# Gates by tanh, a dummy root ahead of the root's wait and a dummy Gelu behind it, in a graph layer with routed experts

## The chip, the cores and the metric

The kernel runs on one core of one Trainium2 chip. The metric is the device time of one execution in microseconds (us), as the median over the runs. The core's engines are TensorE (PE, with its weight loads as PEld), VectorE (DVE), ScalarE (ACT), GpSimd (POOL) and SyncE (SP); they run their own instruction streams and meet in semaphores.

## What is computed

The reference is one layer over 6250 nodes of 256 features: a layer norm, a graph aggregation over 200000 edges, a linear-attention mixer, and a mixture of experts. Cut to what matters here:

```python
xn = _layernorm(x)
x = x + gnn(xn, edges) + mix(xn)        # gnn: relu(mean @ W_l.T + b_l + xn @ W_r.T) @ W_ln.T + xn, relu
                                        # mix: gelu(ret @ w1 + b1) @ w2 + b2 + xn
h = _layernorm(x)                       # one root per row: (x - mu) / sqrt(var + eps)
shared = gelu(h @ W1s + b1s) @ W2s + b2s
rw = softmax(h @ Wr)                    # 8 experts
topw, topi = top_k(rw, 2)
topw = topw / sum(topw)                 # two gates per row that add up to 1
out = x + shared + sum over the two experts e of gate_e * (gelu(h @ W1p[e] + b1p[e]) @ W2p[e] + b2p[e])
```

The two gates depend on the difference of the two largest logits only. With d = second largest minus largest, the gates are 1/(1+exp(d)) and exp(d)/(1+exp(d)); the same two numbers are 0.5 - 0.5 tanh(d/2) and 0.5 + 0.5 tanh(d/2).

## The kernel before, in words

Nodes lie in 49 tiles of 128. Edges are sorted by target and cut into 66 iterations of 4 groups of 768 edges. POOL fetches the source rows of each group with 6 indirect DMAs (`gather_edges`, L709), DVE builds one-hot windows, and TensorE sums them (`window_sums` L1728, `place` L1765). POOL's gather of a group waits until TensorE has summed the group three places before it, so POOL runs at most three groups ahead.

The first 7 iterations also take the attention sums. Every later iteration carries at most one *step*, and each engine holds a `Plan` that says which parts run in it. There are 48 node steps in the loops: `first` makes node tile p (mean, gnn, mix, second layer norm), `second` does the shared expert and the routing of tile q, one behind, and in 40 of them `pair` runs 256 gathered rows through one routed expert. After the last node step come 24 `single` expert units (4 to a step), and at the very end the last tile goes through all experts by itself. Parts are wrapped in `plan.during(...)`, a compare and a branch on each engine; a step ends with `plan.after()` and the loop's branch.

The order is written out by hand and is the same in every step. On TensorE (`node`): group 0 of the edges, `pair_up` 0 to 3 (L1954), `transpose_xf` (L1768, waits for the normed tile), `pair_up` 4 and 5, `pair_down` 0 and 1 (L1965, each waits for a Gelu of the pair), `logits` (L1885), `pair_up` 6 and 7, group 1, `pair_down` 2 to 7, `shared_up` 0 to 3 (L1921), group 2, the transposes of the next tile, `shared_up` 4 to 7, `shared_down` (L1927), `sage` (L1894, L1896), `mix_hidden` (L1904), group 3, `gnn` (L1911), `mix` (L1916), `pair_rows` (L1768).

On ScalarE (`node`): a dummy Gelu (L934), `pair` (8 Gelus, L870) with `copy_xf` (L882) in the middle of it, Gelus 0 to 3 of the shared expert (L888), `copy_turned` (L905), Gelus 4 to 7, `hidden` (Relu L910, Gelu L914), `keep_xf` (L899), `exps` (L893), `copy_pair` (L876), and `root` (L920). A function of ScalarE needs its set of tables loaded; the loads (ACT_TABLE_LOAD) aren't written in the kernel, the build puts them in and the profile shows each under the line of the instruction behind it.

On VectorE the end of a step is `gnn_mix` (L1480 to L1484), `shared_out` (L1489, L1492), `normalise` (L1497 to L1506, with the wait for the root between L1502 and L1504), and `payload` (L1466 to L1473), which turns the exponential into the two gates and hands them with the rows to POOL, whose `scatter_slots` (L728) waits for them. `pair_out` (L1375 to L1380) frees the sums of the pair, and `add_pair` (L737) on POOL adds them to the output.

Of the kernel before, what the change touches and what calls it, by code (L numbers as in the profile page):

```python
# [8 lines left out]
ALU = mybir.AluOpType  # L9
ACT = mybir.ActivationFunctionType  # L10
# [5 lines left out]
P = 128  # L16
NODES, D = 6250, 256
# [52 lines left out]
RW = D + 2  # L70
# [131 lines left out]
def gps_layer(nc, x, idx, dst, wl, bl, wr, wln, wkv, bkv, wq, bq, kvg, kvb, w1, b1, w2, b2, wrt,  # L202
# [3 lines left out]
    with ctx:  # L206
        def sb(name, shape, dt=F32):
            return ctx.enter_context(nc.sbuf_tensor(name, shape, dt))
# [4 lines left out]
        def sem(name):  # L213
            return ctx.enter_context(nc.semaphore(name))
# [10 lines left out]
        zero_s = sb("zero_s", [P, D])  # L225
# [79 lines left out]
        xfp_s = sb("xfp_s", [P, TOPK, RW])  # L305
# [28 lines left out]
        eps_s = sb("eps_s", [P, 1])  # L334
# [17 lines left out]
        hm_s = sb("hm_s", [P, NH2])  # L352
        nb_s = sb("nb_s", [P, XCH])
        c_s = sb("c_s", [P, 2])
        warm_s = sb("warm_s", [P, 1])
        rt_s = sb("rt_s", [P, 4, E])
        ri_s = sb("ri_s", [P, E], U32)
        oh_s = sb("oh_s", [P, TOPK, E])
# [3 lines left out]
        rv_s = sb("rv_s", [P, 16])  # L362
# [49 lines left out]
        S = {n: sem(f"s_{n}") for n in names}  # L412
# [386 lines left out]
        def _(act):  # L799
# [58 lines left out]
            plan = Plan(act, first=FIRSTS, second=SECONDS, pair=PAIRING, pick=PICKING)  # L858

            def pair(at, between):  # L860

                act.reg_add(pairs, pairs, 1)
                k = act.snap(pairs, min_val=1, max_val=PAIRS)
                act.wait_ge(S["rb"], k)
                for j in range(KF):
                    if j == at:
                        between()
                    if j % 2 == 0:
                        act.wait_ge(S["dh"], k * KF + j + 2)
                    nc.scalar.activation(hid2_s[:, j, :], h_wide[j], ACT.Gelu,  # L870
                                         bias=b1_h[0][:, j:j + 1]).then_inc(S["dgl"], 1)
# [7 lines left out]
            def copy_xf(q):  # L879
                act.wait_ge(S["txf"], q)  # L880
                act.wait_ge(S["y"], q)
                nc.scalar.activation(xft_s[:, :, :], p_t[:, 0:2, :], ACT.Copy).then_inc(S["xfc"], 1)  # L882

            def gelus(q, *js):
                for j in js:
                    if j % HALF == 0:
                        act.wait_ge(S["h"], q * KF + j + HALF)
                    nc.scalar.activation(hid_s[:, j, :], h_one[j], ACT.Gelu,  # L888
                                         bias=b1s_s[:, j:j + 1]).then_inc(S["gl"], 1)

            def exps(q):
                act.wait_ge(S["mx"], q)
                nc.scalar.activation(rv_s[:, 1:2], rv_s[:, 0:1], ACT.Exp).then_inc(S["ex"], 1)  # L893

            def keep_xf(q):
                act.wait_ge(S["xf"], q)
                act.wait_ge(S["sc"], 32 * q)
                for k in range(TOPK):
                    r = nc.scalar.activation(xfp_s[:, k, 0:D], xf_s[:, :], ACT.Copy)  # L899
                r.then_inc(S["xfp"], 1)  # L900

            def copy_turned(p):
                act.wait_ge(S["tm"], p + 1)
                act.wait_ge(S["mix2"], p + 1)
                nc.scalar.activation(xt_s[:, :, :], p_t[:, :, :], ACT.Copy).then_inc(S["tc"], 1)  # L905

            def hidden(p):
# [7 lines left out]
                                             bias=c1_s[:, j:j + 1])  # L915
                r.then_inc(S["g1"], 1)

            def root(p):
                act.wait_ge(S["ve2"], p + 1)
                nc.scalar.activation(sd_s[:, 0:1], ve_s[:, 0:1], ACT.Sqrt).then_inc(S["sd2"], 1)  # L920

            def copy_xt(s, h):
                act.wait_ge(S["yt"], s + 1)
                nc.scalar.activation(yxt_s[h], p_t[:, 0:KD, :], ACT.Copy).then_inc(S["ytc"], 1)

            def node(it):
                p, q = plan.tile(), plan.behind()

                def behind():
                    with plan.during("second"):  # L930
                        copy_xf(q)

                with plan.during("second"):
                    nc.scalar.activation(warm_s[:, :], zero_s[:, 0:1], ACT.Gelu)  # L934
                with plan.during("pair"):
                    pair(HALF, behind)
                with act.Else():
                    behind()
                with plan.during("second"):
                    gelus(q, 0, 1, 2, 3)  # L940
                with plan.during("first"):
                    copy_turned(p)
                with plan.during("second"):
                    gelus(q, 4, 5, 6, 7)
                with plan.during("first"):
                    hidden(p)
                with plan.during("second"):
                    keep_xf(q)
                if it is not None:
                    word.look_up(it + 1)  # L950
                with plan.during("second"):
                    exps(q)
                with plan.during("pick"):
                    copy_pair()
                with plan.during("first"):
                    root(p)
# [23 lines left out]
                    node(it)  # L980

            act.wait_ge(S["span"], 2)
            word = Word(act, word_s[0:1, 0, :], WIDE * (TOTAL + 1) - 1)
            word.look_up(KI)
            with act.Fori(KI, NI) as it:
# [22 lines left out]
        def _(dve):  # L1008
            V = nc.vector
            own = Own(dve, S["own_dve"], (S["const"], 3))  # L1010
# [317 lines left out]
            plan = Plan(dve, first=FIRSTS, second=SECONDS, pair=PAIRING, pick=PICKING)  # L1328
# [133 lines left out]
            def payload(p):  # L1462

                dve.wait_ge(S["ex"], p + 1)
                own.step(V.tensor_scalar(rv_s[:, 4:5], rv_s[:, 1:2], 1.0, None, ALU.add))  # L1466
                own.step(V.reciprocal(rv_s[:, 5:6], rv_s[:, 4:5]))
                dve.wait_ge(S["sc"], 32 * p)
                V.tensor_copy(posi_s[:, :], rv_s[:, 8:10])
                V.tensor_scalar(xfp_s[:, :, D:D + 1].squeeze(2).bitcast(I32), tcol_s[:, NT:NT + 1].to_broadcast([P, TOPK]),  # L1470
                                tcol_s[:, ds(p * -1 + NT, 1)], None, ALU.add)
                V.tensor_copy(xfp_s[:, 0, D + 1:RW], rv_s[:, 5:6])
                V.tensor_tensor(xfp_s[:, 1, D + 1:RW], rv_s[:, 5:6], rv_s[:, 1:2], ALU.mult  # L1473
                                ).then_inc(S["pay"], 1)

            def gnn_mix(p):
# [206 lines left out]
            normalise(TILES)  # L1683
            choose(NT)
            dve.wait_ge(S["ex"], NT + 1)
            own.step(V.tensor_scalar(rv_s[:, 4:5], rv_s[:, 1:2], 1.0, None, ALU.add))
            own.step(V.reciprocal(rv_s[:, 5:6], rv_s[:, 4:5]))
            own.step(V.tensor_tensor(rv_s[:, 4:5], rv_s[:, 5:6], rv_s[:, 1:2], ALU.mult))
            own.step(V.tensor_scalar(route_s[:, :], oh_s[:, 0, :], rv_s[:, 5:6], None, ALU.mult))
            own.step(V.scalar_tensor_tensor(out=route_s[:, :], in0=oh_s[:, 1, :], scalar=rv_s[:, 4:5], in1=route_s[:, :],  # L1690
                                            op0=ALU.mult, op1=ALU.add))
# [536 lines left out]
```

## Time and profile before

| | us |
|---|---|
| median of 3 runs (2561.5 to 2564.32) | 2562.54 |
| span of the profiled execution, first to last instruction | 3223.2 |
| TensorE busy | 2364.9 |
| VectorE busy | 1123.1 |
| ScalarE busy | 1325.2 |
| GpSimd busy | 1774.7 |

The profiled execution's own time is its span; the page tells no other. It is 661 us longer than the median of the runs. All durations of rows come from that one execution. "Busy" counts an engine's own work, without waits and without branches and register instructions. In the rows, "x" before a number is a count of instructions, "L" a line of the kernel, "<-" in a wait names who ended it, and "remote" or "issue" there means that the profile names no instruction.

### The profile page before, as it was taken

How to read it: one execution, taken by the hardware profiler on the slowest of the kernel's cores; microseconds unless marked ns; L12 is line 12 of the kernel's file. 1: busy time of each engine (PE TensorE's matmuls, PEld its weight loads, DVE VectorE, ACT ScalarE, POOL GpSimd, SP SyncE). 2: the span in 40 equal slices, each digit the busy share in tenths (PEclk: the TensorE clock that was granted, in tenths of full speed). 3: DMA queues.
4: the chain of work that ended last, by engine and by line, in shares of the span. 5: the costliest groups of instructions: out<-in, count | busy, mean ns of one | idle time of the engine just before them, and what ended most of it. 6: DMA issues, size and time to landing. Idle time of an engine off the chain costs nothing. (4 is left out here: it accounts for less than half of the span.)

```text
span 3223.2 us, 61707 instructions
## 1 busy us (share of the span) xinstructions
PE 2364.9 (73%) x13164; PEld 1758.2 (55%) x13165; DVE 1123.1 (35%) x4375; ACT 1325.2 (41%) x2339; POOL 1774.7 (55%) x1786
## 2 busy tenths in 40 slices
PE   1778565656788788788787788877878774358879
PEld 0334344435566566666666666666666552146668
DVE  7444333333333333333333333333333322212221
ACT  3333144434545445445544544544554421112223
POOL 1666455655555555565565565565565566626640
PEclk9888677778999989899998999999899877679999
DMA  7332223333444444444453544444544443377644
GB/s 236 83 86 85 85 83 91 92 90 115 143 136 124 143 129 130 144 144 119 144 146 113 147 143 120 145 144 113 146 145 124 129 146 88 94 222 241 194 131 143
DMA packets 273734, 424.98 MB, mean 132 GB/s; under 512 B 76425, under 2 KB 202185, under 8 KB 272938
## 3 DMA queue, kind: packets, MB, share of 16 engines
q0 software_dynamic: 94880, 231.75, 26.2%
q1 hardware_dynamic: 172058, 183.19, 17.9%
q10 hardware_dynamic: 6384, 6.42, 0.6%
q14 instruction: 383, 3.14, 0.3%
q8 instruction: 29, 0.48, 0.1%
HBM read 380.74 MB, written 40.48 MB: 131 GB/s over the span
## 5 line engine op out<-in xcount | busy, mean ns | idle before, releaser
L709 POOL DMA_INDIRECT region<-xn_d,idx_s x1566 | 1498.7, 957 | 1048.2 <-issue 467.2
L1765 PE MATMUL p_agg<-part_s,placehot 96*128 96x258 f32 x528 | 197.2, 458 | 233.8 <-DVE part_s L1219 174.0
L1728 PE MATMUL p_agg<-region,winhot 128*32 128x258 f32 x3168 | 336.4, 430 | 32.1 <-issue 30.2
L1965 PE MATMUL p_y<-region 128*128 128x256 f32 x1280 | 309.8, 393 | 56.1 <-ACT region L870 44.5
L1154 DVE TENSOR_TENSOR late<-late,p_agg 128x258 f32 x218 | 92.2, 423 | 728.6 <-issue 407.4
L1965 PEld LDWEIGHTS p_y<-region 128*128 128x128 f32 x1280 | 240.0, 193 | 122.8 <-ACT region L870 58.1
L888 ACT ACTIVATE work<-p_h,b1s_s 128x128 f32<-128x128 f32 x384 | 109.5, 368 | 427.6 <-PE p_h L1921 301.2
L1954 PE MATMUL p_h<-wkv_s,region 128*128 128x256 f32 x960 | 255.6, 421 | 37.2 <-issue 23.7
L1921 PE MATMUL p_h<-xft_s,w1s_s 128*128 128x128 f32 x1536 | 216.6, 291 | 52.4 <-issue 52.1
L1927 PE MATMUL p_y<-w2s_s,work 128*128 128x256 f32 x768 | 228.2, 424 | 35.0 <-DVE wkv_s L1380 27.4
L1765 PEld LDWEIGHTS p_agg<-part_s,placehot 96*128 96x128 f32 x528 | 97.0, 212 | 270.4 <-DVE part_s L1219 196.7
L1954 PEld LDWEIGHTS p_h<-wkv_s,region 128*128 128x128 f32 x960 | 196.8, 212 | 86.0 <-issue 57.3
L1921 PEld LDWEIGHTS p_h<-xft_s,w1s_s 128*128 128x128 f32 x1536 | 201.7, 205 | 73.4 <-issue 71.1
L1728 PEld LDWEIGHTS p_agg<-region,winhot 128*32 128x32 f32 x3168 | 120.9, 118 | 202.0 <-issue 159.1
L728 POOL DMA_INDIRECT slot_d<-xfp_s,posi_s x96 | 95.7, 997 | 243.0 <-DVE xfp_s L1473 227.0
L1927 PEld LDWEIGHTS p_y<-w2s_s,work 128*128 128x128 f32 x768 | 156.2, 214 | 64.1 <-issue 41.9
L870 ACT ACTIVATE region<-p_h,b_h 128x256 f32<-128x256 f32 x240 | 96.5, 473 | 167.1 <-remote 86.0
L1147 DVE TENSOR_TENSOR winhot<-row_s,iota_s 128x192 f32<-128x192 f32 (+1 forms) x265 | 95.1, 359 | 179.3 <-issue 171.8
L1219 DVE COPY part_s<-p_agg 96x258 f32<-96x258 f32 x264 | 111.5, 422 | 90.3 <-issue 47.0
L737 POOL DMA_INDIRECT out_rows<-wkv_s,stok_s x80 | 129.5, 1618 | 24.4 <-issue 24.4
L905 ACT ACTIVATE xt_s<-p_t 128x512 f32<-128x512 f32 x49 | 29.3, 597 | 238.3 <-remote 144.7
L888 ACT ACT_TABLE_LOAD x96 | 123.2, 1283 | 2.1 <-issue 0.4
(316 smaller groups left out, 3815.4 us busy)
## 6 DMA issues: line engine op xcount, KB each, us to landing
region<-in_w1p SPq DMA_DIRECT2D x60, 1024.0 KB, 7.9
region<-in_w2p SPq DMA_DIRECT2D x60, 1024.0 KB, 7.2
region<-xn_d,idx_s POOLq DMA_INDIRECT x1566
rows_s<-slot_d SPq DMA_DIRECT2D x40, 258.0 KB
region<-in_x SPq DMA_DIRECT2D x7, 896.0 KB, 12.9
xn_d<-region ACTq DMA_DIRECT2D x7, 896.0 KB, 4.1
rows<-in_x SPq DMA_DIRECT2D x49, 128.0 KB
xnr_s<-xn_d SPq DMA_DIRECT2D x49, 128.0 KB
```

Source lines behind the costliest of these rows:

```text
L709: pool.indirect_dma_start(out=ring[b][:, u, 0:D], out_offset=None, in_=xn_d, in_offset=IND(ap=idx_s[:, b, u:u + 1], axis=0)).then_inc(s_ro ...
L728: pool.indirect_dma_start(out=slot_d, out_offset=IND(ap=posi_s[:, k:k + 1], axis=0), in_=xfp_s[:, k, :], in_offset=None).then_inc(S["sc"], 16)
L737: pool.indirect_dma_start(out=out, out_offset=IND(ap=stok2_s[:, h:h + 1], axis=0), in_=yg2_s[:, h, :], in_offset=None, compute_op=ALU.add) ...
L870: nc.scalar.activation(hid2_s[:, j, :], h_wide[j], ACT.Gelu, bias=b1_h[0][:, j:j + 1]).then_inc(S["dgl"], 1)
L888: nc.scalar.activation(hid_s[:, j, :], h_one[j], ACT.Gelu, bias=b1s_s[:, j:j + 1]).then_inc(S["gl"], 1)
L1219: V.tensor_copy(part_s[0:QW, :], p_win).then_inc(S["part"], 1)
L1728: m = mm(p_win[j * WIN:(j + 1) * WIN, :], winhot[:, b % 2, PARTS[j][r], :], ring[b][:, PARTS[j][r], :], start=r == 0, stop=r == len(PARTS[ ...
L1765: mm(p_place, placehot[0:QW, b % 2, :], part_s[0:QW, :], start=True, stop=True).then_inc(S["placed"], 1)
L1921: m = mm(h_one[j], w1s_s[:, k, j * P:(j + 1) * P], xft_s[:, k, :], start=k == 0, stop=k == KD - 1)
L1927: m = mm(p_y[:, 0, :], hid_s[:, j, :], w2s_s[:, j, :], start=j == 0, stop=j == KF - 1)
L1954: m = mm(h_wide[j], w1p_s[0][:, c, j * P:(j + 1) * P], xgt_s[:, c, :], start=c == 0, stop=c == KD - 1)
L1965: m = mm(p_y[:, h, :], hid2_s[:, j, h * P:(h + 1) * P], w2p_s[0][:, j, :], start=j == 0 and h == 0, stop=j == KF - 1, skip_group_check=True)
```

## The change

The second gate's exponential becomes a Tanh of half its argument, and VectorE makes both gates from it with one instruction each in place of an addition, a reciprocal, a copy and a product. The dummy Gelu at the head of the node step goes. `root` gets a dummy Sqrt ahead of its wait and a dummy Gelu behind its Sqrt, and one more dummy Gelu runs before the loop. By its own words nine of the eleven table loads of a node step go.

```diff
--- before.py
+++ after.py
@@ -352,7 +352,7 @@
         hm_s = sb("hm_s", [P, NH2])
         nb_s = sb("nb_s", [P, XCH])
         c_s = sb("c_s", [P, 2])
-        warm_s = sb("warm_s", [P, 1])
+        warm_s = sb("warm_s", [P, 2])
         rt_s = sb("rt_s", [P, 4, E])
         ri_s = sb("ri_s", [P, E], U32)
         oh_s = sb("oh_s", [P, TOPK, E])
@@ -890,7 +890,7 @@
 
             def exps(q):
                 act.wait_ge(S["mx"], q)
-                nc.scalar.activation(rv_s[:, 1:2], rv_s[:, 0:1], ACT.Exp).then_inc(S["ex"], 1)
+                nc.scalar.activation(rv_s[:, 1:2], rv_s[:, 0:1], ACT.Tanh, scale=0.5).then_inc(S["ex"], 1)
 
             def keep_xf(q):
                 act.wait_ge(S["xf"], q)
@@ -915,9 +915,14 @@
                                              bias=c1_s[:, j:j + 1])
                 r.then_inc(S["g1"], 1)
 
+            def warm_gelu():
+                nc.scalar.activation(warm_s[:, 1:2], zero_s[:, 0:1], ACT.Gelu)
+
             def root(p):
+                nc.scalar.activation(warm_s[:, 0:1], eps_s[:, 0:1], ACT.Sqrt)
                 act.wait_ge(S["ve2"], p + 1)
                 nc.scalar.activation(sd_s[:, 0:1], ve_s[:, 0:1], ACT.Sqrt).then_inc(S["sd2"], 1)
+                warm_gelu()
 
             def copy_xt(s, h):
                 act.wait_ge(S["yt"], s + 1)
@@ -930,8 +935,6 @@
                     with plan.during("second"):
                         copy_xf(q)
 
-                with plan.during("second"):
-                    nc.scalar.activation(warm_s[:, :], zero_s[:, 0:1], ACT.Gelu)
                 with plan.during("pair"):
                     pair(HALF, behind)
                 with act.Else():
@@ -980,6 +983,7 @@
                     node(it)
 
             act.wait_ge(S["span"], 2)
+            warm_gelu()
             word = Word(act, word_s[0:1, 0, :], WIDE * (TOTAL + 1) - 1)
             word.look_up(KI)
             with act.Fori(KI, NI) as it:
@@ -1463,14 +1467,12 @@
 
 
                 dve.wait_ge(S["ex"], p + 1)
-                own.step(V.tensor_scalar(rv_s[:, 4:5], rv_s[:, 1:2], 1.0, None, ALU.add))
-                own.step(V.reciprocal(rv_s[:, 5:6], rv_s[:, 4:5]))
                 dve.wait_ge(S["sc"], 32 * p)
                 V.tensor_copy(posi_s[:, :], rv_s[:, 8:10])
                 V.tensor_scalar(xfp_s[:, :, D:D + 1].squeeze(2).bitcast(I32), tcol_s[:, NT:NT + 1].to_broadcast([P, TOPK]),
                                 tcol_s[:, ds(p * -1 + NT, 1)], None, ALU.add)
-                V.tensor_copy(xfp_s[:, 0, D + 1:RW], rv_s[:, 5:6])
-                V.tensor_tensor(xfp_s[:, 1, D + 1:RW], rv_s[:, 5:6], rv_s[:, 1:2], ALU.mult
+                V.tensor_scalar(xfp_s[:, 0, D + 1:RW], rv_s[:, 1:2], -0.5, 0.5, ALU.mult, ALU.add)
+                V.tensor_scalar(xfp_s[:, 1, D + 1:RW], rv_s[:, 1:2], 0.5, 0.5, ALU.mult, ALU.add
                                 ).then_inc(S["pay"], 1)
 
             def gnn_mix(p):
@@ -1683,9 +1685,8 @@
             normalise(TILES)
             choose(NT)
             dve.wait_ge(S["ex"], NT + 1)
-            own.step(V.tensor_scalar(rv_s[:, 4:5], rv_s[:, 1:2], 1.0, None, ALU.add))
-            own.step(V.reciprocal(rv_s[:, 5:6], rv_s[:, 4:5]))
-            own.step(V.tensor_tensor(rv_s[:, 4:5], rv_s[:, 5:6], rv_s[:, 1:2], ALU.mult))
+            V.tensor_scalar(rv_s[:, 5:6], rv_s[:, 1:2], -0.5, 0.5, ALU.mult, ALU.add)
+            own.step(V.tensor_scalar(rv_s[:, 4:5], rv_s[:, 1:2], 0.5, 0.5, ALU.mult, ALU.add))
             own.step(V.tensor_scalar(route_s[:, :], oh_s[:, 0, :], rv_s[:, 5:6], None, ALU.mult))
             own.step(V.scalar_tensor_tensor(out=route_s[:, :], in0=oh_s[:, 1, :], scalar=rv_s[:, 4:5], in1=route_s[:, :],
                                             op0=ALU.mult, op1=ALU.add))
```

## Rows read from the trace of the kernel before

**Rows 1.** The page: busy times, and three lines of its 40 slices.
```profile
PE 2364.9 (73%) x13164; PEld 1758.2 (55%) x13165; DVE 1123.1 (35%) x4375; ACT 1325.2 (41%) x2339; POOL 1774.7 (55%) x1786
...
PE   1778565656788788788787788877878774358879
...
PEclk9888677778999989899998999999899877679999
DMA  7332223333444444444453544444544443377644
```

**Rows 2.** The waits, PE: who ended them, us in total, times, longest.
```profile
PE p_t L1768 <- DVE rows L1506: 69.0, 33, 5.7
...
PE p_y L1965 <- ACT region L870: 44.5, 28, 2.8
PE p_a L1916 <- ACT act_s L914: 42.1, 29, 3.9
...
PE p_a L1894 <- ACT xt_s L905: 30.0, 19, 3.5
PE p_t L1768 <- DMA late<-slot_d: 28.5, 1, 28.5
```

**Rows 3.** Groups of ScalarE's instructions by line and form.
```profile
L888 ACT ACT_TABLE_LOAD x96 | 123.2, 1283 | 2.1 <-issue 0.4
...
L893 ACT ACT_TABLE_LOAD x49 | 62.9, 1283 | 0.9
```

**Rows 4.** Timeline of ScalarE, the end of one step and the head of the next.
```profile
1841.54 0.60 ACT L876 ACTIVATE wkv_s<-p_t 128x512 f32<-128x512 f32 x1
1842.15 1.28 ACT L920 ACT_TABLE_LOAD   x1
1847.17 0.20 ACT L920 ACTIVATE sd_s<-ve_s 128x1 f32<-128x1 f32 x1 [3.73 <-DVE ve_s L1502]
1848.97 1.28 ACT L934 ACT_TABLE_LOAD   x1 [1.60 <-issue]
1850.26 0.20 ACT L934 ACTIVATE warm_s<-zero_s 128x1 f32<-128x1 f32 x1
1850.47 1.28 ACT L870 ACT_TABLE_LOAD   x1
1851.77 1.57 ACT L870 ACTIVATE region<-p_h,b_h 128x256 f32<-128x256 f32 x4
```

**Rows 5.** Timeline of PE, the first pair_down of another step.
```profile
2037.69 1.89 PE L1954 MATMUL p_a<-wkv_s,region 128*128 128x256 f32 x8
2041.56 2.50 PE L1965 MATMUL p_y<-region 128*128 128x256 f32 x8 [1.98 <-ACT region L870]
```

**Rows 6.** The source view of L870: PE's weight loads that waited for it.
```profile
  PEld p_y L1965: 58.1, 32
```

**Rows 7.** The waits, ScalarE and PE: time idle behind a load, and two smaller waits.
```profile
ACT xt_s L905 <- remote: 144.7, 29, 6.8
...
ACT act_s L914 <- remote: 61.2, 26, 4.5
...
PE p_h L1954 <- ACT wkv_s L876: 13.4, 6, 4.0
...
PE p_c L1885 <- ACT xft_s L882: 22.8, 6, 5.1
```

**Rows 8.** Groups of POOL's instructions by line and form.
```profile
L709 POOL DMA_INDIRECT region<-xn_d,idx_s x1566 | 1498.7, 957 | 1048.2 <-issue 467.2 <-remote 289.6 <-PE p_agg L1728 225.2
L737 POOL DMA_INDIRECT out_rows<-wkv_s,stok_s x80 | 129.5, 1618 | 24.4 <-issue 24.4
L728 POOL DMA_INDIRECT slot_d<-xfp_s,posi_s x96 | 95.7, 997 | 243.0 <-DVE xfp_s L1473 227.0 <-issue 16.0
L746 POOL DMA_INDIRECT out_rows<-late,stok_s x20 | 32.6, 1629 | 6.1 <-issue 6.1
```

**Rows 9.** Timeline of POOL: first gather and the next; last gather and what follows.
```profile
81.46 1.07 POOL L709 DMA_INDIRECT region<-xn_d,idx_s  x1 [55.45 <-PE p_agg L1728]
82.83 1.20 POOL L709 DMA_INDIRECT region<-xn_d,idx_s  x1 [0.30 <-issue]
...
3101.14 1.00 POOL L709 DMA_INDIRECT region<-xn_d,idx_s  x1 [0.30 <-issue]
3102.45 1.63 POOL L746 DMA_INDIRECT out_rows<-late,stok_s  x1 [0.30 <-issue]
```

## The prediction, made blind

> **What bounds the kernel now.** I read the page first. TensorE is busy for 73% of the span, no other engine for more than 55% [rows 1]; from the 11th slice to the 33rd its digit is 7 or 8, so the stretch of pair steps is TensorE's, with small holes. The list of waits says whose fault the holes are [rows 2]: the root's chain on VectorE (69.0 us at L1768), and ScalarE: its pair Gelus (44.5 us at L1965, 28 times), its mixer Gelu (42.1 us at L1916, 29 times), its copy of the turned tile (30.0 us at L1894). Then I read what ScalarE does there. Each table load takes 1283 ns, whichever line it stands under [rows 3], and the next instruction follows within 20 ns: 1842.15 is the end of a copy and the start of a load. Eleven loads a step are 14.1 us of ScalarE, but ScalarE is busy for only 41%, so most of them lie in time in which it waits anyway. What counts is the few behind which TensorE stands.
>
> One thing must be said ahead of the sum. The profiled execution spans 3223.2 us and the median is 2562.5 us. Some of its holes will be smaller in a plain run. I take gains in microseconds from this one execution (3223.2 less the sum) and carry the same number over to the median, with the caution that a hole can't give more than it has.
>
> **The pair's first Gelu (root to L870).** The Sqrt starts at 1847.17. Branches and registers of the step's end follow, and the engine idles 1.60 us, to 1848.97. Then come a load, the dummy Gelu, a second load, and the first pair Gelu at 1851.77, 4.60 us behind the start of the Sqrt [rows 4]. In another step TensorE ends pair_up 5 at 2039.58, and L1965 starts at 2041.56 after 1.98 us of waiting for this Gelu [rows 5]. Afterwards the only load (1.28) and the dummy (0.20) stand directly behind the Sqrt. If the branches run beside them, as they now run while ScalarE is idle, the Gelu starts about 1.80 + 0.3 to 0.5 = 2.1 to 2.3 us behind the Sqrt's start, 2.3 us or more earlier: the whole wait goes. If they run one after the other, it is 0.20 + 1.28 + 0.20 + 1.60 = 3.28, 1.32 us earlier. I take the first, for the sequencer has nothing to wait for in a load: 44.5 us. The low end is 1.32 x 28 = 37, the high end 58.1, the same stall as the weight loads show it [rows 6]. Next to be late there is nothing of ScalarE's: the chain goes on into pair_down.
>
> By the Trainium skill (ScalarE: Activation LUTs, What ACT_TABLE_LOAD costs) a switch costs 1283 ns and a drain of about 1380 ns on top. The first half agrees with the trace; of the drain the trace shows nothing, since 20 ns after a load the next ACTIVATE starts (1850.47 + 1.28 and 1851.77 in [rows 4]). By the page the root-to-Gelu piece would save over 5 us, still capped by the same wait of TensorE.
>
> **Mixer Gelu (L914).** A load lies between Relu and Gelu. But ScalarE then sat idle 61.2 us in 26 of 49 steps before L914, behind its load [rows 7]: there it was hidden. In the other 23 it was worth at most 1.28 each, 29 us; below, 0. I take 8, nearer the low end, since most of the 42.1 us falls into steps of the first kind.
>
> **Copy of the turned tile (L905).** Idle behind the load in at least 29 steps [rows 7]; at most 20 x 1.28 = 26 us, below 0. I take 4.
>
> **Copy of the pair's rows (L876).** Three loads ahead of it go (L899, L893, L876). TensorE waited 13.4 us for it, 6 times [rows 7]. I take 5; bounds 0 and 13.4.
>
> **The steps without a pair (8 of 48).** L1885 waited 22.8 us for L882, 6 times [rows 7]. The 2.3 us from above would give 6 x 2.3 = 14; a wait for VectorE's part comes right behind it, so I take 5, bounds 0 and 14.
>
> **The single units and the last tile.** The load of L967 goes from the head of each of 6 steps, the loads around the last tile too, with some 8 us at most, and 0 at least: 1.
>
> **VectorE's payload.** An addition and a reciprocal with their own waits go, about 0.5 us a step, ahead of POOL's wait for the payload (227.0 us at L728 [rows 8]). No engine but POOL waits for it. It is free as long as POOL has room; if POOL has none, it is part of the second rival. The Tanh stands for the Exp, one for one. The dummy Sqrt adds 0.2 us in front of a wait that ScalarE reaches early (3.73 us in [rows 4]), and the load itself already stood ahead of that wait: 0. If that cover were gone, it would be 0.2 x 49 = 10 us of loss.
>
> Sum on TensorE's chain: 44.5 + 8 + 4 + 5 + 5 + 1 = 67.5 us.
>
> **What gives some of it back.** POOL. Its gathers take 957 ns each and start 0.30 us behind one another [rows 8, 9]. Work without any wait: 1566 x 1.257 = 1968, 96 x 1.297 = 125, 80 x 1.918 = 153, 20 x 1.93 = 39, together 2285 us. The first gather starts at 81.5, and behind the last one lie 3223.2 - 3102.5 = 120.7. That makes 2487 us, so a plain run of 2562.5 leaves POOL at most 75 us of waiting. POOL also waits when the single units open (TensorE itself stands for 28.5 us there [rows 2]); I leave 30 us for such waits that no table load touches. So at most 45 us of the 67.5 can come out: **2562.5 - 45 = 2517.5 us**, and 3178 us in the profiled execution.
>
> **The rivals.**
>
> *POOL is the bound.* If its 1.257 us hold in plain runs and further waits stand (the longest of the opening and those on lists and payload, some 50 to 55 us), only 20 to 25 us of slack exist: 2540 us. For it: the narrow 75 us. Against it: POOL is busy for 55% of the span [rows 1], and its records are rough. Its chance is 0.25.
>
> *All hidden.* Plain steps have the root's chain late by more, and the Gelu isn't what TensorE stands on: 2562 us, within 5. Against it: the wait at L1965 comes in 28 of 40 pair steps and is no accident of one. 0.10.
>
> *The loads don't go, or not all.* Now every branch with an activation has a load of its own. If they are placed anew in each branch whatever ran before, L870 keeps its load, though the dummy's place has changed: 0.20 + 1.28 + 0.20, branches beside, + 1.28, the Gelu 3.3 us behind the Sqrt in place of 4.60, and some 25 us come out: 2538 us. If only the Tanh's set is another than the Gelu's, two loads a step stay, off the pair's first Gelu: 2522 us. Together 0.06. The trace of before agrees with the first, a load in each branch, and can't show the second.
>
> *More than the cap.* POOL is faster in plain runs, and TensorE gives all of its waits for ScalarE: 58 + 20 + 10 + 8 + 10 = 106 us, 2457 us. 0.07.
>
> *Slower.* Pair steps end sooner, so the 1 MB weight loads and the rows of gathers ask for the DMA queues closer together, and gathers land late in front of L1728. With 1.6 us late in each of 40 steps it costs 64, less the 45 won: 2581 us. It decides from 1.1 us a step on. For it: the DMA digit is 4 or 5 in these slices [rows 1]. Against it: gathers run up to three groups ahead. 0.05.
>
> **How the numbers follow.** The forecast's own case (TensorE's waits go, POOL caps them) has 0.47, with 2490 to 2535 as its range. Slower than any change that a measurement can tell (0.2%, 5 us) needs the last rival and half a chance of its kind elsewhere: 0.05. Same: 0.10 and what the POOL rival has of a complete bound, 0.13. Faster: 0.82. The range takes in the forecast's case, the POOL rival and the partial loads, to 2556 above, and below to 2482, the forecast less half of what lies between the cap and 106; 2 in 10 are left out.
>
> **What would show it.** Right: two loads a node step, near 100 in all (49 roots with 2, and a few), all 1283 ns; no ACT_TABLE_LOAD under L870; the first pair Gelu 2.1 to 2.3 us behind the Sqrt; L1965's wait for ScalarE under 10 us; ScalarE's busy time down by about 48 x 9 x 1.28 = 555 us. POOL's wait for the payload stays or shrinks. Wrong: the wait at L1965 gone and the time the same (then POOL, or the root's chain L1768, grew by as much); or loads still under each branch; or L1728 waiting for landings where it didn't. The forecast is wrong above 2550 or below 2490 by its size, and in kind if L1965 still waits.

## The result, and the profile after

| | median, us (lowest to highest) | ratio to before |
|---|---|---|
| before | 2562.62 (2556.20 to 2567.23, 16 runs) | |
| after | 2554.30 (2546.71 to 2558.74, 16 runs) | 0.9972 (0.9963 to 0.9980) |

The change makes the kernel about 8 us faster (5 to 9 us by the interval), where 45 us were forecast. The sign holds and the size doesn't. The range, 2482 to 2556, holds by less than 2 us, in its top part, which stood there for two of the rivals.

The profiled execution on which the prediction rests turned out to be an odd one: it spans 3223.2 us, and no timed run of that kernel, in any comparison here, lies above 2571. So the kernel before was run again as it stands (the first experiment, called "before, again" below); its profiled execution spans 2556.6 us and is the one that after is compared with. Both profiled executions are single ones; after ran once more (last experiment), and where the two of after differ by as much as a reading needs, the text says so. After's spans 2551.9 us, with 2553.87 as its own time.

The page of after: busy times, and the slices of TensorE and GpSimd (answers to [rows 1]).
```profile
PE 2140.8 (84%) x13164; PEld 1654.9 (65%) x13165; DVE 1103.1 (43%) x4278; ACT 768.7 (30%) x1954; POOL 1777.2 (70%) x1786
...
PE   0888666777999999999999999999999956389979
...
POOL 1477577777777777777777777777777777557720
```
The same line of before, again.
```profile
PE 2135.4 (84%) x13164; PEld 1644.3 (64%) x13165; DVE 1118.1 (44%) x4375; ACT 1325.2 (52%) x2339; POOL 1774.4 (69%) x1786
```
ScalarE lost 1325.2 - 768.7 = 556.5 us of work, and the span shrank by 5. GpSimd is 69% and 70% busy, and this number hides the point: each of its records is followed by 0.30 us that count as idle.

After's groups of ScalarE's table loads (answers to [rows 3]), and its Tanh.
```profile
L919 ACT ACT_TABLE_LOAD x50 | 64.2, 1283 | 1.7 <-issue 0.9
...
L922 ACT ACT_TABLE_LOAD x49 | 62.9, 1283 | 2.6 <-issue 1.5
...
L893 ACT ACTIVATE rv_s<-rv_s 128x1 f32<-128x1 f32 x49 | 9.8, 201 | 0.0
...
L803 ACT ACT_TABLE_LOAD x1 | 1.3, 1283 | 0.6 <-PEq L2219 0.6
```
100 loads are left of 536, two a node step. After's timeline of ScalarE, the end of one step and the head of the next (answers to [rows 4]):
```profile
1472.02 1.28 ACT L922 ACT_TABLE_LOAD   x1
1473.31 0.20 ACT L922 ACTIVATE warm_s<-eps_s 128x1 f32<-128x1 f32 x1
1474.13 0.20 ACT L924 ACTIVATE sd_s<-ve_s 128x1 f32<-128x1 f32 x1 [0.62 <-DVE ve_s L1504]
1474.35 1.28 ACT L919 ACT_TABLE_LOAD   x1
1475.65 0.20 ACT L919 ACTIVATE warm_s<-zero_s 128x1 f32<-128x1 f32 x1
1476.15 1.57 ACT L870 ACTIVATE region<-p_h,b_h 128x256 f32<-128x256 f32 x4 [0.30 <-issue]
```
From the Sqrt that counts to the pair's first Gelu it is 1476.15 - 1474.13 = 2.02 us, against 4.60 before. In this step the dummy Sqrt ends 0.62 us ahead of the value that the root waits for, and costs nothing. It isn't so in all: in 19 of the 49 roots of this execution the Sqrt that counts starts 0.2 to 0.3 us behind its value in place of 0.04 (before, again: 8 roots, 0.18 at most), 4.7 us in all. With GpSimd relieved, below, no root is late.

So the edit did all that it says. What TensorE waits for, after (answers to [rows 2]):
```profile
PE p_agg L1766 <- DVE part_s L1223: 103.9, 57, 5.9
PE p_agg L1729 <- DMA region<-xn_d,idx_s: 91.5, 42, 6.6
...
PE p_t L1769 <- DVE rows L1508: 32.9, 10, 3.8
...
PE p_c L1886 <- ACT xft_s L882: 12.8, 10, 1.5
```
And before, again:
```profile
PE p_agg L1728 <- DMA region<-xn_d,idx_s: 74.4, 37, 6.5
PE p_agg L1765 <- DVE part_s L1219: 71.7, 53, 5.0
...
PE p_c L1885 <- ACT xft_s L882: 37.9, 10, 4.0
PE p_t L1768 <- DVE rows L1506: 34.2, 10, 3.8
PE p_y L1965 <- ACT region L870: 34.1, 28, 2.1
...
PE p_a L1894 <- ACT xt_s L905: 2.2, 3, 0.8
...
PE p_a L1916 <- ACT act_s L914: 0.5, 1, 0.5
```
The wait at L1965 for ScalarE, 34.1 us, is gone from the list. The wait for L882 falls by 25.1. But the wait for VectorE's copy of the group's sums grows by 32.2, and that for the gathered rows by 17.1: 59.2 us taken away, 49.3 handed to others. In the second execution of after these two grow by 47.4 and 3.7, so the sum handed on is firm and its division isn't. The last two lines answer two terms of the forecast: an ordinary execution has next to nothing of the 30.0 and 42.1 us that [rows 2] show for L905 and L914.

Who holds the pair steps is seen on GpSimd. Its timeline of after, one stretch within a pair step:
```profile
1484.03 0.95 POOL L709 DMA_INDIRECT region<-xn_d,idx_s  x1 [0.30 <-PE p_agg L1729]
1485.28 1.01 POOL L728 DMA_INDIRECT slot_d<-xfp_s,posi_s  x1 [0.30 <-issue]
...
1487.89 1.62 POOL L737 DMA_INDIRECT out_rows<-wkv_s,stok_s  x1 [0.30 <-issue]
1489.82 1.00 POOL L709 DMA_INDIRECT region<-xn_d,idx_s  x1 [0.30 <-issue]
```
0.30 us is what lies between any two of its indirect DMAs. A wait that is longer than that would be a hole. Now the first gather of iteration 20 and the first of iteration 56, 864 gathers and 36 pair steps apart, before, again:
```profile
756.77 0.99 POOL L709 DMA_INDIRECT region<-xn_d,idx_s  x1 [0.30 <-issue]
...
2077.02 0.98 POOL L709 DMA_INDIRECT region<-xn_d,idx_s  x1 [0.31 <-issue]
```
The same two gathers of after:
```profile
754.64 0.99 POOL L709 DMA_INDIRECT region<-xn_d,idx_s  x1 [0.30 <-issue]
...
2075.62 0.98 POOL L709 DMA_INDIRECT region<-xn_d,idx_s  x1 [0.30 <-issue]
```
1320.25 us before, 1320.98 after. One pair iteration is 36.7 us, and GpSimd's own issue makes 24 x 1.257 + 2 x 1.30 + 2 x 1.92 = 36.6 of it. These 36 steps, half the kernel's time, are GpSimd's, and no table load can touch them.

Outside that stretch I added up all of GpSimd's idle time beyond the usual 0.30, between its first and its last gather: 67.6 us before, again, and 59.8 after.

| stretch (by iteration) | before, again | after | Tanh alone | dummies moved alone |
|---|---|---|---|---|
| 0 to 7 | 21.3 | 21.8 | 22.1 | 22.2 |
| 8 to 19 | 5.4 | 0 | 0 | 2.9 |
| 20 to 59 | 0 | 0 | 0 | 0 |
| 60 to the last gather | 40.9 | 38.0 | 41.2 | 38.4 |

7.8 us of these gaps went, and the median moved by 8.3. (The last two columns are experiments below.) The profiled execution itself gained less, since GpSimd's first gather came 1.0 us later in it and its records were 2.8 us longer in all: the last gather starts 4.0 us sooner. Each column is one execution; the second one of after has 21.4, 0, 0 and 36.6, so differences of 1 or 2 us in the last row mean nothing.

The table says where GpSimd has gaps, not who holds those stretches. For iterations 8 to 19 the list of waits tells more. TensorE's waits in that stretch, before, again:
```profile
PE p_c L1885 <- ACT xft_s L882: 35.0, 9, 4.0
...
PE p_agg L1765 <- DVE part_s L1219: 26.1, 9, 3.8
PE p_y L1965 <- ACT region L870: 5.8, 3, 2.1
```
After:
```profile
PE p_agg L1766 <- DVE part_s L1223: 49.9, 12, 5.9
...
PE p_c L1886 <- ACT xft_s L882: 12.3, 9, 1.5
```
ScalarE's two waits give up 28.5 us, and VectorE's grows by 23.8. So here it is VectorE that takes the gain; the five-gather kernels below show the same.

### The profile page after: what moved, and what is told of

The parts are those of the page before. It is cut to its first block, busy times and chain, and to the rows that moved or that the text cites. A ratio compares the mean times of both kernels' runs of the same rounds, so it can differ in the third digit from the quotient of the medians.

```text
span 2551.9 us, 61074 instructions
## 1 busy us (share of the span) xinstructions
PE 2140.8 (84%) x13164; PEld 1654.9 (65%) x13165; DVE 1103.1 (43%) x4278; ACT 768.7 (30%) x1954; POOL 1777.2 (70%) x1786
## 3 DMA queue, kind: packets, MB, share of 16 engines
q0 software_dynamic: 94880, 231.75, 33.1%
q14 instruction: 382, 3.13, 0.4%
## 4 chain that ended last, share of the span: by engine, by line
PE 41%; issue 20%; POOL 14%; DVE 10%; DMA 6%; DVEq 5%; ACT 1%; SPq 1%; POOLq 1%; ACTq 0%
POOL region L709 10%; PE p_agg L1729 6%; PE p_y L1966 5%; DMA region<-xn_d,idx_s 5%; PE p_h L1922 4%; PE p_y L1928 3%; PE p_h L1955 3%; PE p_agg L1766 3%; PE p_h L2053 3%; POOL out_rows L737 2%; DVEq L171 2%; PE p_a L2084 2%; POOL slot_d L728 2%; PE p_t L1769 1%; PE p_h L2118 1%
## 5 line engine op out<-in xcount | busy, mean ns | idle before, releaser
L1729 PE MATMUL p_agg<-region,winhot 128*32 128x258 f32 x3168 | 317.4, 423 | 101.0 <-DMA region<-xn_d,idx_s 91.5
L1966 PE MATMUL p_y<-region 128*128 128x256 f32 x1280 | 293.5, 382 | 0.0
L1766 PE MATMUL p_agg<-part_s,placehot 96*128 96x258 f32 x528 | 183.9, 431 | 127.5 <-DVE part_s L1223 103.9
L888 ACT ACTIVATE work<-p_h,b1s_s 128x128 f32<-128x128 f32 x384 | 109.8, 368 | 505.4 <-PE p_h L1922 505.4
L1955 PE MATMUL p_h<-wkv_s,region 128*128 128x256 f32 x960 | 229.3, 389 | 1.7 <-issue 1.7
L1928 PE MATMUL p_y<-w2s_s,work 128*128 128x256 f32 x768 | 203.7, 390 | 0.0
L1955 PEld LDWEIGHTS p_h<-wkv_s,region 128*128 128x128 f32 x960 | 177.4, 191 | 40.3 <-issue 19.1
L1922 PE MATMUL p_h<-xft_s,w1s_s 128*128 128x128 f32 x1536 | 200.3, 287 | 0.0
L1766 PEld LDWEIGHTS p_agg<-part_s,placehot 96*128 96x128 f32 x528 | 90.9, 201 | 162.3 <-DVE part_s L1223 127.5
L1928 PEld LDWEIGHTS p_y<-w2s_s,work 128*128 128x128 f32 x768 | 144.0, 198 | 18.6 <-issue 1.4
L737 POOL DMA_INDIRECT out_rows<-wkv_s,stok_s x80 | 129.7, 1621 | 24.4 <-issue 22.9
L870 ACT ACTIVATE region<-p_h,b_h 128x256 f32<-128x256 f32 x240 | 99.0, 472 | 148.1 <-PE p_h L1955 140.5
L876 ACT ACTIVATE wkv_s<-p_t 128x512 f32<-128x512 f32 x40 | 23.9, 598 | 304.6 <-PE p_t L1769 298.4
L970 ACT ACTIVATE work<-p_h,b_h 128x128 f32<-128x128 f32 x192 | 55.0, 371 | 120.9 <-PE p_h L2053 74.1
```

What stands on the lines that cost most here:

```text
L737: pool.indirect_dma_start(out=out, out_offset=IND(ap=stok2_s[:, h:h + 1], axis=0), in_=yg2_s[:, h, :], in_offset=None, compute_op=ALU.add) ...
L870: nc.scalar.activation(hid2_s[:, j, :], h_wide[j], ACT.Gelu, bias=b1_h[0][:, j:j + 1]).then_inc(S["dgl"], 1)
L888: nc.scalar.activation(hid_s[:, j, :], h_one[j], ACT.Gelu, bias=b1s_s[:, j:j + 1]).then_inc(S["gl"], 1)
L1729: m = mm(p_win[j * WIN:(j + 1) * WIN, :], winhot[:, b % 2, PARTS[j][r], :], ring[b][:, PARTS[j][r], :], start=r == 0, stop=r == len(PARTS[ ...
L1766: mm(p_place, placehot[0:QW, b % 2, :], part_s[0:QW, :], start=True, stop=True).then_inc(S["placed"], 1)
L1922: m = mm(h_one[j], w1s_s[:, k, j * P:(j + 1) * P], xft_s[:, k, :], start=k == 0, stop=k == KD - 1)
```

## The experiments

Each ran beside the kernel before on the same chip; ratios are to it.

**Before, again**: no edit.

> The kernel before, unchanged, for an execution to set beside the one of after. Theory (POOL is the bound): in a pair iteration 24 gathers, 2 scatters and 2 adds follow one another with 0.3 us between them, about 36.9 to 37.1 us an iteration, against 36.7 to 36.9 in the trace of after; the span is near 2560, not 3223. Rival (ScalarE's tables bind TensorE): pair iterations of 37.5 us or more, with POOL waiting some 0.7 us or more in each for the payload or for TensorE. Time ratio 1.000.

Measured: 2559.24 us in 11 runs, ratio 0.9992 (0.9981 to 1.0002), span 2556.6. A pair iteration is 36.7 us, as expected, and not the rival's 37.5. Of the 227 us for which GpSimd waited for the payload [rows 8], 5.1 are left, in 4 waits, while its gathers take the same 957 ns. So the prediction's prices for GpSimd hold, and its waits, TensorE's above all, belong to an execution 667 us longer than this one. TensorE's busy time was 229.5 us longer there, at a granted clock of 0.87 against 0.93; the rest is waiting, and what caused it isn't shown.

**GpSimd relieved: five gathers of six in each group**, in before and in after. The sixth tile of 128 edges is left zero, so a sixth of the edge places is left out of the graph sum; TensorE's and VectorE's work is the same.
```diff
-            for b in range(PADG):
+            for b in range(RING):
                 nc.gpsimd.memset(ring[b][:, :, 0:D], 0.0)
...
-                for u in range(U):
+                for u in range(U - 1):
...
-                    pe.wait_ge(s_row[b], 16 * U * rounds(it, b))
+                    pe.wait_ge(s_row[b], 16 * (U - 1) * rounds(it, b))
```

> Leaves out the sixth gather of each group (one edge in six is summed from zeros), everything else of before kept, TensorE's products too: POOL's work falls by 261 x 1.26 = 328 us, 5 us an iteration. Theory (POOL is the bound): the 27 iterations without a pair fall by nearly 5 us each, the pair iterations until TensorE's chain with its waits for ScalarE ends them; 2380 to 2450 us. Rival (TensorE's chain is already the bound): pair iterations stay at 36.9, 2450 to 2500 us.

> The same sixth gather left out in the kernel after. Theory (POOL hid the gain): now the table loads' gain comes out, 1 to 2 us in each of 40 pair iterations, 40 to 80 us under the kernel before with 5 gathers. Rival (the table loads are hidden by something else than POOL): it ends within 10 us of the kernel before with 5 gathers.

Measured: before 2487.45 us, ratio 0.9710 (0.9695 to 0.9725); after 2462.57, ratio 0.9610 (0.9595 to 0.9625). The change is worth 24.9 us here, three times as much as with six gathers. Both expectations hoped for more: 2380 to 2450 us for before, and 40 to 80 us for the change. Before ends within its rival's 2450 to 2500, but its pair steps didn't stay: they fell by 1.2 us each, from 36.7 to 35.5: another chain stands that close behind GpSimd. TensorE's waits, before with five gathers:
```profile
PE p_agg L1765 <- DVE part_s L1219: 74.8, 43, 8.8
...
PE p_y L1965 <- ACT region L870: 62.6, 38, 2.1
PE p_c L1885 <- ACT xft_s L882: 38.9, 10, 4.0
```
After with five gathers:
```profile
PE p_agg L1766 <- DVE part_s L1223: 138.2, 80, 8.0
...
PE p_c L1886 <- ACT xft_s L882: 13.4, 10, 1.4
```
Of the waits for landed gathers 4.1 and 2.8 us are left, so GpSimd is off the path. Between them the wait for L870 goes whole (62.6), and the wait for `part_s` grows by 63.4. The 36 pair steps shrink from 2032.71 - 756.16 = 1276.6 us to 2010.18 - 750.09 = 1260.1, 0.46 us each, though ScalarE is 2.6 us earlier in each. The timelines of after with five gathers show where it stops, first TensorE:
```profile
1521.69 1.89 PE L1966 MATMUL p_y<-region 128*128 128x256 f32 x8
...
1526.77 0.70 PE L1766 MATMUL p_agg<-part_s,placehot 96*128 96x258 f32 x2 [1.01 <-DVE part_s L1223]
```
then VectorE:
```profile
1519.79 0.14 DVE L1475 TENSOR_SCALAR xfp_s<-rv_s 128x1 f32<-128x1 f32 x1
1525.31 0.42 DVE L1158 TENSOR_TENSOR late<-late,p_agg 128x258 f32 x1 [5.37 <-issue]
...
1526.29 0.42 DVE L1223 COPY part_s<-p_agg 96x258 f32<-96x258 f32 x1
```
VectorE ends the payload at 1519.93 and then does nothing for 5.37 us in which it waits for nobody: the branches and registers at the end of the step stand there. Then come its sum, the windows and the copy of group 0's sums, and TensorE, which now has the pair's Gelus in time, stands in front of L1766 for 1.01 us. This chain comes next behind ScalarE's. The chain view of the same 5.37 us shows that most of it is one piece, at the closing branch of VectorE's loop (L1674):
```profile
1521.17 0.07 DVEq L1674
1521.23 3.13 issue
1524.37 0.22 DVEq L1674
```
Such a hole, 2.7 us or longer, stands there in all 58 passes of the loop, in before and after with six gathers too; at the ends of the other engines' loops it is at most 0.24 us. What VectorE does in it isn't recorded.

In the first 20 iterations the two kernels gain nothing from the missing gathers. TensorE's first window sum of iteration 20, before, again, and before with five gathers:
```profile
745.16 1.07 PE L1728 MATMUL p_agg<-region,winhot 128*32 128x258 f32 x12
...
745.62 1.07 PE L1728 MATMUL p_agg<-region,winhot 128*32 128x258 f32 x12
```
In after it starts at 739.85, in after with five gathers at 739.95. I had expected every iteration without a pair to fall by nearly 5 us. GpSimd is all but full there too, and yet it isn't the limit. The change is worth some 5.5 us up to this point, whether or not GpSimd is relieved.

**A memset on GpSimd behind each group, and a wait for it**, in after: more work for GpSimd alone.
```diff
+            pool.sem_inc(S["spin"], 1 + PADG)
...
+                nc.gpsimd.memset(spin_s[:, :], 0.0).then_inc(S["spin"], 1)
+                pool.wait_ge(S["spin"], group)
```

> The kernel after with one memset of 128x16 on POOL and a wait for it behind each group's gathers, 261 in all, each some 0.15 to 0.3 us. Theory (POOL is the bound): the whole of it comes out in the time, 40 to 80 us slower than after, less the single units' part. Rival (POOL has slack of a us or more an iteration): under 15 us.

Measured: 2905.17 us, ratio 1.1334 (1.1317 to 1.1352), 351 us over after; 40 to 80 were expected. The direction is the one of a kernel that GpSimd holds; the size was four times too small. GpSimd's timeline of this run:
```profile
1505.55 0.14 POOL L714 MEMSET spin_s<- 128x16 f32 x1
1509.17 0.95 POOL L711 DMA_INDIRECT region<-xn_d,idx_s  x1 [3.48 <-issue]
...
1516.60 0.13 POOL L714 MEMSET spin_s<- 128x16 f32 x1
1517.77 0.95 POOL L711 DMA_INDIRECT region<-xn_d,idx_s  x1 [1.05 <-issue]
```
The memset takes 0.13 us and starts as the gather before it ends, but the next gather starts 1.17 us behind the last one's end, 0.87 more than usual, and at the end of an iteration 3.62, 3.3 more. Three of the first kind and one of the second are 5.9 us a step, and a pair step took (2397.57 - 855.00) / 36 = 42.85 us by its gathers' starts, 6.2 more than after's. All of what was added to GpSimd in a pair step came out in the time.

**Four more small instructions of VectorE** (0.72 us) ahead of the payload, in both kernels with five gathers.
```diff
+                for _ in range(4):
+                    own.step(V.tensor_scalar(spin_s[:, 0:1], tcol_s[:, 0:1], 1.0, None, ALU.add))
                 dve.wait_ge(S["sc"], 32 * p)
```

> The kernel after with 5 gathers (the sixth edge of each six left out, as before), and four short VectorE instructions more at the head of each payload, each waiting for the one ahead, some 0.19 us each, 0.76 us a step. Theory (with the pair's first Gelu early, VectorE's way from the normed tile over the payload and the loop's end to the next window's sums, L1223, ends a pair step): the whole 0.76 comes out in some 40 steps, 25 to 36 us over after with 5 gathers. Rival (TensorE's own work ends the step): under 8 us.

> The same four instructions in the kernel before with 5 gathers. Theory: there TensorE stands 1.6 us for the pair's first Gelu, and VectorE's way runs beside it with some 0.5 to 1 us to spare, so a part of the 0.76 us is hidden: 0 to 20 us over before with 5 gathers, less than in the kernel after. Rival (both kernels end on VectorE alike): the same 25 to 36 us in both.

Measured: after 2505.93, ratio 0.9791 (0.9775 to 0.9808), against 0.9610 without them: 46 us more. Before 2521.48, ratio 0.9861 (0.9845 to 0.9877), against 0.9710: 39 us more (by the ratios, since this pair ran on another chip; the profiled spans grew by 44 and 32). By the gathers' starts the 36 pair steps grew by 24.4 us in after (0.72 x 36 = 26 is what was put in) and by 21.9 in before, where I had expected VectorE to have room. So VectorE's chain is the limit in after with five gathers, and it was nearly the limit in before already, which is why 2.6 us at ScalarE gave only 0.46. Of the rest most came in iterations 8 to 17 (11.3 us in after, 6.9 before), where 7.2 were put in: VectorE's chain is the limit there too. Both kernels lost more in all than expected (25 to 36 and 0 to 20 us); why a step without a full pair loses more than the 0.72 in after stays open.

**The two halves of the change with five gathers.** Dummies moved, exponential and old gates kept:

> With 5 gathers (sixth edge left out): the dummies as in after, but Exp and the old four instructions for the gates as in before. The pair's first Gelu is early, VectorE's payload is long by 0.4 us. Theory: L1965's wait goes, VectorE's way is 0.4 us longer than in after with 5 gathers, in 40 steps 10 to 16 us over it: 2472 to 2480. Rival (the payload's length is free): within 4 us of after with 5 gathers, 2462.

Tanh and short gates, dummies where they were before:

> With 5 gathers (sixth edge left out): Tanh and the short gates, but the dummies where they are in before. Theory: TensorE's wait for the pair's first Gelu stays whole, so it ends with before with 5 gathers, within 6 us of 2487. Rival (the payload or the loads of L893 and L876 bring the gain): 10 us or more under it.

Measured: moved 2470.46, ratio 0.9661 (0.9645 to 0.9677); Tanh 2486.87, ratio 0.9718 (0.9702 to 0.9734), against 0.9710 for before and 0.9610 for after. The first comes in just under its 2472 to 2480, the second as expected.

One thing must be known of these halves: neither takes the table loads away. Before has 536, after 100, the Tanh alone 534, the moved dummies alone 537. With the Exp kept, each branch has its load still, L870's too (moved dummies, five gathers):
```profile
1489.83 1.28 ACT L870 ACT_TABLE_LOAD   x1 [0.26 <-issue]
```
and its wait at L1965 falls from 62.6 us only to 12.2:
```profile
PE p_y L1969 <- ACT region L870: 12.2, 38, 0.8
```
The moved dummies alone bring the pair's first Gelu 1.3 us forward (3.27 us behind the Sqrt), both halves together 2.6. The 36 pair steps take 1258.8 us with the dummies moved and 1276.3 with the Tanh alone, against 1276.6 before and 1260.1 after. So the pair steps have their whole gain from the first 1.3 us; the loads that go with the Exp and the other 1.3 us add nothing, which agrees with VectorE as the next limit. Nor does the shorter payload give anything there: VectorE's way from the root's input (`ve_s`) to the end of the copy to `part_s` is 8.43 us in after and 8.53 with the dummies moved, for the 0.39 us that the payload saves the stretch behind it is 0.30 longer. How much needs both halves is less sure. The ratios give 12.5 us for the dummies, nothing for the Tanh and 25.6 for both, so 13 for the two together, give or take 5; the plain medians leave 7 and the profiled spans 3. The gathers' starts place 5 of it in iterations 8 to 17 (343.1 us with the dummies moved, 337.9 in after).

**The two halves with six gathers, after once more, and after without the dummy Sqrt.**

> All 6 gathers. Tanh and the short gates alone, the dummies as in before. Theory (POOL is the bound in the pair steps): within 4 us of before, 2562. Rival (POOL's earlier payload brings after its 8 us): 6 us or more under before.

> All 6 gathers. The dummies as in after, with Exp and the old gates. Theory: what after gains comes from places where POOL isn't the bound (the first pair steps, the single units, the last tile) and from tables, not from the gates: 4 to 8 us under before. Rival: within 2 us of before.

> The kernel after, unchanged, on the same chip as the two parts: 6 to 10 us under before. If the parts add, tanh_only's and move_only's gains make it up within 3 us.

> The kernel after without the dummy Sqrt. Theory: the load for the Sqrt stands ahead of its wait anyway, as in the trace of before, so nothing changes: within 2 us of after. Rival (the dummy is what gets the load ahead of the wait): 1.28 us later in each of 49 roots, of which POOL hides most: 2 to 10 us over after.

The kernel before, beside them, had 2560.76.

| | median, us | ratio |
|---|---|---|
| Tanh and short gates alone | 2557.36 | 0.9976 (0.9964 to 0.9987) |
| dummies moved alone | 2559.64 | 0.9994 (0.9984 to 1.0005) |
| after, again | 2552.50 | 0.9969 (0.9956 to 0.9982) |
| after, without the dummy Sqrt | 2556.21 | 0.9977 (0.9963 to 0.9990) |

At most 4 us from the Tanh and 4 to 8 from the dummies were expected. By the ratios it is 6 (3 to 9) and 1.5, by the medians 3.4 and 1.1, and GpSimd's gaps shrink by 4.2 and 4.1. The dummies' half is less than expected and not to be told from nothing; which half is the larger isn't shown. In the pair steps, where the dummies work, nothing can be had. Iterations 8 to 16 have no pair yet, and up to iteration 19 GpSimd does wait, for the payload (before, again):
```profile
715.52 1.01 POOL L728 DMA_INDIRECT slot_d<-xfp_s,posi_s  x1 [1.72 <-DVE xfp_s L1473]
```
The Tanh's half takes an addition and a reciprocal out of just that chain, and there the wait goes to 0; the dummies take it to 2.9. After, again, is 8 us under before, as expected; by the ratios the halves add up to it, by the medians they leave 4 us. Without the dummy Sqrt the median is 3.7 us higher, where less than 2 were expected, but whether the dummy gives anything can't be told: the intervals of after with it and without it overlap. It isn't what brings the load ahead of the root's wait: without it there are the same 49 loads for the Sqrt, and in 34 of 49 roots the Sqrt still waits for its value behind the load.

## Why the prediction was right or wrong

**Loads and ScalarE: right.** Two a step, 100 in all, none under L870, L888 or L914; 556.5 us of ScalarE gone (about 555 forecast); the first pair Gelu 2.02 us behind the Sqrt in the step shown and 1.96 as the median (2.1 to 2.3 forecast), so the branches do run beside the load. The "over 5 us" that the prediction gave for the root-to-Gelu piece isn't borne out: it is 2.6. The rival *The loads don't go, or not all* is out for after. What it describes, a Gelu 3.3 us behind the Sqrt, is what the moved dummies alone gave with the Exp kept (3.27). By the Trainium skill (ScalarE activation tables: per-element evaluation and per-set limits, Table sets in the compiler and the runtime) loads are placed per block, and its list (ScalarE: Activation LUTs, Table sets) doesn't put Tanh beside Gelu. After's trace agrees with neither: L893 is a branch of its own between Gelus, has the Tanh, and no load stands under it.

**44.5 us for the pair's first Gelu: the wait went, the time didn't.** 44.5 was of the odd execution; an ordinary one has 34.1, also 28 times. But that is the small error. With GpSimd relieved the wait is 62.6 us, all of it goes, and 16.5 come out in the pair steps. The sentence that failed first is *Next to be late there is nothing of ScalarE's: the chain goes on into pair_down*. I asked only whether ScalarE would be late again, and not who else had to arrive before the step's end. VectorE's way from the normed tile to `part_s` came only some 0.5 us before it in each pair step; the prediction put that wait of TensorE's at nothing.

**8 + 4 + 5 + 5 + 1 us for the smaller terms: two had nothing to come from, one was far too small and went to VectorE.** In an ordinary execution TensorE waits 0.5 us for L914 and 2.2 for L905, so the 8 and the 4 weren't there. The wait for L882 (priced at 5, 14 at most) fell by 25.1, nearly all of it in iterations 8 to 16; VectorE's chain took most, and some 5 us came out there. For the other two no gain shows. The whole change, with GpSimd relieved, gives 24.9 us in place of 67.5.

**The payload at no cost or gain: wrong in a small way.** I named it free "as long as POOL has room". In iterations 8 to 19 GpSimd waited for it, and the 5.4 us that went there are most of the 8. But GpSimd isn't the limit of that stretch, as the five-gather kernels show; its wait is where the gain is seen, and VectorE's chain, which the Tanh shortens and ScalarE's earlier work feeds, is, as far as the runs show, where it came from. The dummy Sqrt, put at 0, is in the way of 19 roots by 4.7 us in all; whether any of it reaches the time isn't shown.

**What gives some of it back: the right engine and the step that failed.** I worked out that GpSimd's own work fills 2487 us and leaves 75 of waiting, and then left only 30 of them to waits "that no table load touches". What stayed is 59.8 of 67.6: 22 us in the opening, 17 of them at iteration 7 for the lists, and about 40 from iteration 60 on, where TensorE has the single units and sums late. The 30 was picked; the trace of an ordinary execution would have given it. And I spread the room over all steps, though it lies in three places, with none at all in the 36 pair steps where the 44.5 us were to come from. In the trace I had, GpSimd waited 227 us for the payload inside those steps, which looked like room. It belonged to that execution alone: 2487 + 227 for the payload + 170 for TensorE's sums (225.2 [rows 8] less the 55.4 ahead of the first gather, which the 2487 hold already) is 2884, far beyond 2562, so these waits could not exist in a plain run. The sum I made spoke against the row, and I used both.

**The rivals.** *POOL is the bound* (0.25, 2540 us) is what happened in the pair steps, with still less room than its 20 to 25 us. *All hidden* (0.10) is nearest in the time (2562; the 2554.3 is 8 below it, and its margin was 5), but its reason is not what happened: at L1965 TensorE did stand on the Gelu. *Slower*: TensorE's wait for landed gathers rose from 74.4 to 91.5 us, but only to 78.1 in the second execution of after. Nothing speaks for colliding DMA queues: GpSimd issues at the same pace, and the packets of its queue took 33.5% of the DMA engines' time before and 33.1% and 33.7% in the two executions of after. Nothing got slower by it. *More than the cap*: not with six gathers. Its part for the range below was added up wrongly, too: half of what lies between 45 and 106 is 30.5, which makes 2487 and not 2482; the result lies far from either.

The range held by luck rather than by its reasons: it reached to 2556 for a POOL rival at 2540 and for loads that stay, and 2554.3 comes of neither. What would have to shrink first is GpSimd's 36.6 us per pair step: 28 indirect DMAs. With 24 the kernel is 75 us faster, but leaves edges out; none with fewer that does the whole sum was tried.

## What to carry to other kernels

Add up the issue time of the engine with the most back-to-back instructions over one steady iteration, with the fixed gap behind each, and compare it with the iteration's length from the trace: if they are equal, as 36.6 and 36.7 here, no wait of another engine in that stretch is worth anything, however long the list shows it. All but equal isn't enough: iterations 8 to 19 left GpSimd 5 us of gaps in some 410, and taking a sixth of its gathers away didn't shorten them. Take work off the suspected engine and see. And a saving on one chain is worth no more than the distance to the next one: 2.6 us at ScalarE gave 0.46. What a cap leaves must be placed, stretch by stretch, before a saving is set against it. And hold the profiled execution's span against the timed runs first: where they differ, its waits aren't those of the runs.

## What the runs showed of the hardware that was not expected

- One profiled execution of a program can be 26% longer than all the others (3223.2 against 2556.6 us). GpSimd's and ScalarE's records have the same lengths in both (957 ns a gather; 1325.2 us busy); TensorE's grew, 2364.9 against 2135.4 us, at a mean granted clock of 0.87 against 0.93. What held it up stays open.
- A memset of 0.13 us between indirect DMAs of GpSimd, with a wait for it, costs 0.87 us within an iteration and 3.3 at its end. The sequencer's records say why. In after the branches and registers at the end of iteration 20 run from 785.2 to 787.6 us, beside the gather that starts at 785.62 and the scatter behind it, and cost nothing. In the kernel with the memset they come after it, from 1505.7 to 1508.4, and the next gather comes behind them. The memset and the wait weren't tried apart.
- VectorE's loop has a hole of 2.7 us or more at its closing branch in all 58 passes (3.13 us in the step shown), in which nothing is recorded. ScalarE's and GpSimd's loops have 0.1 to 0.2 us there. The hole is more than a third of VectorE's 8.4 us from the root's input to `part_s`, the chain that ate the gain.
- Table loads went together or not at all: with only the Exp taken out 534 are left, with only the dummies moved 537, of 536 before; with both, 100. So in these kernels it isn't settled branch by branch.
- A table load is 1283 ns in all 100 cases, and in the step shown the dummy Gelu starts 20 ns behind it (1474.35 + 1.28, then 1475.65).
